# A vision tower on one core: image step reordered into 12 runs of one tile shape, router product a step later, keys doubled by DMA, expert weights and gathers earlier

### Which function is being tuned?

```python
# tokens: x is (32, 3, 256, 256)
gray = einsum('bchw,c->bhw', x, w)
edge = abs(conv3x3(gray, scharr)).sum(axis=1) / 2          # two filters
h = concatenate([cls_tok, edge], axis=1)                   # 257 rows of 256
# attention, 16 heads of 16, on a layer norm of h
u, v, q, k = split(silu(layernorm(h) @ W1 + b1), 4)
attn = silu(einsum('bhqd,bhkd->bhqk', q, k)) / S
h = h + layernorm(einsum('bhqk,bhkd->bqhd', attn, v) * u, gamma, beta) @ W2 + b2
# experts, on a layer norm xf of h
ri = concatenate([xf, mean, std, min, max, l2, near_zero_share], -1)
probs = softmax(gelu(ri @ r1_w.T + r1_b) @ r2_w.T)         # 32 experts, top 2
xe = xf[idx]                                               # cap rows for each expert
gate, up = split(einsum('eci,eji->ecj', xe, w_up), 2)
ye = einsum('ecj,eoj->eco', silu(gate) * up, w_down)
out = zeros.at[idx].add(w * ye) + shared groups of the same form (a_up, a_down)
return h + out
```

### Which lines change?

TensorE's list for a step is put in another order, so that pieces of one tile shape stand together in 12 runs where there were 16. The router's product and its statistics rows are made a step later (f = n - 3), and each engine's list follows. PSUM banks and the waits that guard them are assigned anew. The keys were doubled into 32-row groups by two stream shuffles on VectorE and then split; now they are split at half the size, copied in place, and the other halves are moved by eight DMAs of 16 partitions each. The mean's square moves to ScalarE, and the added epsilons and two scaled statistics move to GpSimd. In the expert loop the third and fourth pieces of an expert's weights are split earlier, and rows are gathered three experts ahead in the issue order instead of two. The two buffers of rows stay, and so do the waits that guard them. The lists of ScalarE, VectorE and SyncE for an image step are reordered in the same way as TensorE's; of those lists only TensorE's is shown.

```diff
-        mom = s1("mom", [P, 3, 2])
+        mom = s1("mom", [P, 2, 2])
         ones = s1("ones", [P, 1])
+        ks = s1("ks", [P, 2, 2, D], f32r)
...
-        BANK = {"A0": 1, "A1": 0, "B0": 1, "B1": 1, "B2": 1, "B3": 1, "B4": 1, "D3": 0}
+        BANK = {"A0": 0, "B0": 1, "B1": 1, "B2": 1, "B3": 1, "B4": 0, "D3": 0}
...
+        def conv_bank(m, hf):
+
+            return ps_f[hf == 1 and m != 1]
...
-            return ps_f[m >= NB - 2]
+            return ps_f[1] if m >= NB - 3 else ps_av[0]
...
-            def proj_q(n, b):
+            def proj_q(b):
                 pe.wait_ge(xt_done, b + 1)
-                if n == -1:
-                    pe.wait_ge(abs_done, 3)
                 feature_rows(bank("B1"), 2 * D, qk_ps)
 
             def proj_k(b):
                 pe.wait_ge(qk_act, 2 * b + 1)
                 feature_rows(bank("B2"), 3 * D, qk_ps)
 
-            def proj_u(b):
-                pe.wait_ge(qk_act, 2 * b + 2)
...
+            def proj_u(n, b):
+                if n == -1 or not has(b + 1):
+                    pe.wait_ge(qk_act, 2 * b + 2)
+                else:
+                    pe.wait_ge(abs_done, 2 * b + 4)
                 feature_rows(bank("B3"), 0, uv_ps)
 
             def proj_v(b):
-                pe.wait_ge(uv_act, 2 * b + 1)
+                if b == 0:
+                    pe.wait_ge(abs_done, 4)
+                elif b == 1:
+                    pe.wait_ge(abs_done, 5)
+                else:
+                    pe.wait_ge(h2_done, b - 1)
...
+                    wait(pe, pre_done, m - 2)
...
             def proj_out_first(d):
                 pe.wait_ge(zt_done, d + 1)
+                out_half(ps_av[1][:, 0:WO], 0)
+
+            def square_sums(d):
+                pe.wait_ge(ysum_done, d + 1)
                 if has(d + 1):
                     pe.wait_ge(clt_out, d + 2)
                 else:
                     pe.wait_ge(cls_kept, NB)
-                out_half(ps_av[1][:, 0:WO], 0)
...
-                if has(c):
-                    cls_scores(c)
+                f = n - 3
                 if has(a):
-                    conv(n, a, 0)
-                if has(e):
-                    router_turn(e)
-                if has(c):
-                    cls_turn(c)
+                    conv(a, 0)
+                if has(f):
+                    stats_turn(f)
                 if has(b):
                     rows_turn(n, b)
                 if has(c):
+                    cls_scores(c)
                     score(r, c, 0)
+                if has(f):
+                    router_pre(f)
+                if has(b):
+                    proj_q(b)
+                if has(c):
+                    cls_turn(c)
+                if has(e):
+                    router_turn(e)
+                if has(d):
+                    square_sums(d)
+                if has(c):
+                    score(r, c, 1)
+                if has(b):
+                    proj_k(b)
                 if has(d):
                     proj_out_first(d)
-                    square_sums(d)
-                if has(b):
-                    proj_q(n, b)
-                if has(d):
                     proj_out_last(d)
                 if has(c):
-                    score(r, c, 1)
+                    score(r, c, 2)
                     weighted(c, 0)
-                if has(b):
-                    proj_k(b)
-                if has(c):
-                    score(r, c, 2)
                 if has(a):
-                    conv(n, a, 1)
+                    conv(a, 1)
                 if has(c):
                     weighted(c, 1)
+                    score(r, c, 3)
+                    class_share(c, 0).then_inc(av_full, 1)
+                    class_share(c, 1)
                 if has(b):
-                    proj_u(b)
-                if has(c):
-                    class_share(c, 0).then_inc(av_full, 1)
-                    score(r, c, 3)
-                    class_share(c, 1)
-                if has(e):
-                    stats_turn(n, e)
-                if has(b):
+                    proj_u(n, b)
                     proj_v(b)
                 if has(c):
                     weighted(c, 2)
                     weighted(c, 3)
-                if has(e):
+                if n == NB - 1:
+                    stats_turn(e)
                     router_pre(e)
...
+                def mean_squares():
+                    act.wait_ge(w2_ps, d + 1)
+                    wait(act, mom_step, d)
+                    nc.scalar.activation(mom[:, 0, :], psx[:, 1:3, D], ACT.Square, scale=1.0 / D).then_inc(mean_sq, 1)
...
-                def double_k():
-                    dve.wait_ge(q_ready, b + 1)
-                    shuffled(kn, 2 * b + 2, k_dup)
-
-                def stack_k():
-                    flat_k = kd[(r + 1) % 2][:, :, :, :].rearrange("p e t q -> p (e t q)")
-                    flat_d = dup[:, :, :, :].rearrange("p e t q -> p (e t q)")
-                    dve.wait_ge(k_dup, b + 1)
-                    nc.vector.tensor_copy(flat_k, flat_d).then_inc(k_hi, 1)
+                def split_k():
+                    dve.wait_ge(qk_act, 2 * b + 2)
+                    wait(dve, k_ready, 128 * b)
+                    wait(dve, scores, 4 * (b - 1))
+                    nc.vector.tensor_copy(ks[:, 0, :, :], kn[:, :, :]).then_inc(k_hi, 1)
                     dve.wait_ge(k_hi, b + 1)
-                    nc.vector.scalar_tensor_tensor(flat_k, flat_k.bitcast(f32), cst[:, CUP:CUP + 1], flat_d,
-                                                   ALU.mult, ALU.add).then_inc(k_ready, 1)
+                    nc.vector.tensor_tensor(ks[:, 1, :, :], kn[:, :, :], ks[:, 0, :, :].bitcast(f32), ALU.subtract).then_inc(k_split, 1)
+                    nc.vector.tensor_copy(kd[b % 2][:, 0, :, :], ks[:, 0, :, :].bitcast(f32))
+                    dve.wait_ge(k_split, b + 1)
+                    nc.vector.tensor_copy(kd[b % 2][:, 1, :, :], ks[:, 1, :, :].bitcast(f32)).then_inc(k_own, 1)
...
                 def moments():
 
-                    dve.wait_ge(w2_ps, d + 1)
-                    nc.vector.tensor_copy(mom[:, 0, :], psx[:, 1:3, D]).then_inc(mom_step, 1)
-                    dve.wait_ge(mom_step, 3 * d + 1)
-                    nc.vector.scalar_tensor_tensor(mom[:, 1, :], psx[:, 1:3, D], -1.0 / (D * D), mom[:, 0, :], ALU.mult, ALU.mult).then_inc(mom_step, 1)
-                    dve.wait_ge(mom_step, 3 * d + 2)
-                    nc.vector.scalar_tensor_tensor(mom[:, 2, :], psx[:, 1, WO:WO + 2], 1.0 / D, mom[:, 1, :], ALU.mult, ALU.add).then_inc(mom_step, 1)
-                    dve.wait_ge(mom_step, 3 * d + 3)
-                    nc.vector.tensor_scalar(ve["z"][:, :], mom[:, 2, :], 0.0, LN_EPS * S * S, ALU.max, ALU.add).then_inc(ve_z, 1)
+                    dve.wait_ge(mean_sq, d + 1)
+                    wait(dve, ve_z, d)
+                    nc.vector.scalar_tensor_tensor(mom[:, 1, :], psx[:, 1, WO:WO + 2], 1.0 / D, mom[:, 0, :], ALU.mult, ALU.subtract).then_inc(mom_step, 1)
...
-            def rsqrt(k, ready, done, m):
+            def rsqrt(k, var, least, eps, ready, padded, done, m):
                 pool.wait_ge(ready, m + 1)
+                if least is None:
+                    nc.gpsimd.tensor_scalar(ve[k][:, :], var, eps, None, ALU.add).then_inc(padded, 1)
+                else:
+                    nc.gpsimd.tensor_scalar(ve[k][:, :], var, least, eps, ALU.max, ALU.add).then_inc(padded, 1)
+                pool.wait_ge(padded, m + 1)
                 nc.gpsimd.tensor_tensor(rs[k][:, :], ve[k][:, :], n05[:, 0:2], ALU.pow).then_inc(done, 1)
...
+                def other_k():
+                    sp.wait_ge(k_own, b + 1)
+                    for j in range(4):
+                        for e in range(2):
+                            to, of = 32 * j + 16 * (1 - e), 32 * j + 16 * e
+                            sp.dma_start(kd[b % 2][to:to + 16, e, :, :].bitcast(f32), ks[of:of + 16, 1 - e, :, :].bitcast(f32)).then_inc(k_ready, 16)
...
+                if has(b) and n < 0:
+                    other_k()
+                if has(e):
+                    store_xf(e)
+                if grayed(gm):
+                    store_gray(sp, gm)
+                if grayed(gm + 1) and gm + 1 > AHEAD:
+                    load_x(sp, gm + 1)
+                if has(f):
+                    store_pre(f)
+                if has(b) and n >= 0:
+                    other_k()
...
                 split_down(n, r, 0)
+                split_up(n + 1, 1 - r, 2)
                 if there(n):
                     gate(n, r, 2)
-                split_up(n + 1, 1 - r, 2)
                 weigh(n - 1, 1 - r, 1)
                 turned_hi(n + 1, 1 - r)
+                split_up(n + 1, 1 - r, 3)
                 if there(n):
                     gate(n, r, 3)
-                split_up(n + 1, 1 - r, 3)
...
+                down_lo(n, r, 0)
                 hidden(n, r, 2)
-                down_lo(n, r, 0)
                 hidden_lo(n, r, 2)
```

(201 more changed lines are left out.)

105 lines of the change are left out of this document (52 added, 53 removed).

### What does the profiler show before the change?

One profiled execution on the slowest core, in us unless ns is written; L12 is line 12 of the kernel. 1 busy time (PEld: TensorE's weight loads), 2 busy tenths in 40 slices (PEclk: granted clock), 3 DMA queues, 4 the chain that ended last, 5 costly groups with the idle time before them and its releaser, 6 DMA issues. The chain is left out here.

```text
span 1398.7 us, 33022 instructions
## 1 busy us (share of the span) xinstructions
PE 1218.6 (87%) x12021; PEld 1028.3 (74%) x12021; DVE 1161.0 (83%) x3004; ACT 881.7 (63%) x1544; POOL 489.7 (35%) x494
## 2 busy tenths in 40 slices
PE   4699999999999999999852434699999999999996
PEld 2477777777777777777532333699999999999996
DVE  5689999999999999998788789677777877777773
ACT  1478888888888888888832543455555555555552
POOL 1023333333333333333212000344545554455443
PEclk9799999999999999999965556899999999999998
DMA  9444455445445554541404100455665566556642
GB/s 249 112 126 119 124 142 136 116 132 143 136 115 133 139 136 114 138 116 36 152 18 96 1 0 0 142 157 154 179 190 155 154 189 180 157 154 193 174 117 26
DMA packets 128330, 176.57 MB, mean 126 GB/s; under 512 B 19962, under 2 KB 116620, under 8 KB 124108
## 3 DMA queue, kind: packets, MB, share of 16 engines
q1 hardware_dynamic: 110796, 153.67, 36.7%
q0 software_dynamic: 17408, 21.25, 9.5%
HBM read 133.72 MB, written 41.15 MB: 125 GB/s over the span
## 5 line engine op out<-in xcount | busy, mean ns | idle before, releaser
L866 ACT ACTIVATE at<-ps_s 128x1024 f32<-128x1024 f32 x256 | 249.5, 1035 | 20.0 <-PE ps_s L570 19.9
L2461 POOL DMA_INDIRECT out_rows<-ye,slot_token x96 | 151.2, 1575 | 230.2 <-ACT ye L2306 212.2
L252 PE MATMUL ps_s<-xet,whi 128*128 128x322 f32 x640 | 206.3, 322 | 11.1 <-DVE wlo L2376 9.6
L254 PE MATMUL ps_s<-xet,whi 128*128 128x322 f32 x640 | 199.4, 312 | 0.0
L253 PE MATMUL ps_s<-xet,wlo 128*128 128x322 f32 x640 | 198.9, 311 | 0.0
L2275 ACT ACTIVATE sg<-ps_s 128x322 f32<-128x322 f32 x160 | 70.5, 440 | 172.8 <-PE ps_s L254 172.8
L2376 DVE TENSOR_TENSOR wlo<-raw,whi 128x640 fp32r<-128x640 f32 x192 | 153.9, 817 | 2.3 <-ACT whi L2285 1.3
L2359 DVE TENSOR_TENSOR hm<-ps_s,sg 128x322 f32<-128x322 f32 x128 | 63.3, 494 | 99.6 <-ACT sg L2275 97.6
L252 PEld LDWEIGHTS ps_s<-xet,whi 128*128 128x128 f32 x640 | 121.7, 190 | 19.3 <-issue 15.8
L252 PE MATMUL psx<-whi,hs 128*128 128x256 f32 (+1 forms) x480 | 134.5, 280 | 0.6 <-issue 0.3
L253 PE MATMUL psx<-whi,hs 128*128 128x256 f32 (+1 forms) x480 | 134.5, 280 | 0.0
(11 more groups left out here) (391 smaller groups left out, 3368.4 us busy)
## 6 DMA issues: line engine op xcount, KB each, us to landing
raw<-in_wexp SPq DMA_DIRECT2D x32, 1280.0 KB, 6.5
halo<-gray_dram SPq DMA_DIRECT2D x96, 288.0 KB
xb<-in_x SPq DMA_DIRECT2D x64, 384.0 KB, 4.6
raw<-in_wexp SPq DMA_DIRECT2D x32, 640.0 KB, 8.1
gray_dram<-g SPq DMA_DIRECT2D x32, 256.0 KB, 3.3
out_rows<-h SPq DMA_DIRECT2D x64, 128.0 KB, 1.8
token_rows<-xf SPq DMA_DIRECT2D x64, 128.0 KB, 2.4
pre_dram<-pre SPq DMA_DIRECT2D x30, 128.0 KB, 6.7
```

The costliest lines, as they stand in the source:

```text
L252: nc.tensor.matmul(o, lh, rh, start=first, stop=False)
L254: return nc.tensor.matmul(o, lh, rl, start=False, stop=last)
L866: nc.scalar.activation(at[:, t, 2 * i:2 * i + 2, :, 0:R].rearrange("p j k q -> p (j k) q"), ps_s[i][:, :, :, :].rearrange("p j k q -> p (j ...
L2461: nc.gpsimd.indirect_dma_start(out=out, out_offset=bass.IndirectOffsetOnAxis(ap=slot_token[0:w, 3 * m + st:3 * m + st + 1], axis=0), in_=y ...
```

### How long did it take before?

| | before |
|---|---|
| time, median of 3 runs | 1399.3 us (1398.76 to 1401.44) |
| the profiled execution | 1400.5 us, span 1398.7 us |
| TensorE busy | 1218.6 us (87%) |
| VectorE busy | 1161.0 us (83%) |
| ScalarE busy | 881.7 us (63%) |
| GpSimd busy | 489.7 us (35%) |
| one step in the steady image stage | 20.0 us (15 steps in 300 us) |
| VectorE in 15 such steps: shuffles of k / copy to kd / low part of kd | 20.9 / 10.3 / 19.3 us |

### Faster or slower?

Run time went down by 2.8%.

The changed kernel takes 1360.36 us (median of 4 runs, 1360.01 to 1362.71) against 1399.39 us for the kernel before on the same chip: a ratio of 0.972, 95% interval 0.9707 to 0.9732, or 39.0 us less. The forecast was 1375 us, within 1360 to 1393.

What follows compares the result with a forecast made beforehand. The prediction took TensorE to set the pace, so only its doing or waiting less saves time: 1399.3 - 19 (borders) - 6 (expert stage) + 1 (end) = 1375 us, 8 times in 10 between 1360 and 1393.

Steps and rivals of the forecast that it cites:

- Borders between tile shapes: Image stage, TensorE: four fewer changes of tile shape in each of some 31 full steps, 0.15 us each, saving 19 us.
- VectorE's relief: Image stage: work leaving VectorE (95% busy to under 90%) only buys slack the new order needs; counted as nothing.
- One step's rest at the end: End of image stage: router rows come a step later, so one step's rest may cost 1 or 2 us.
- The expert stage: Expert loop: low weight halves sooner save perhaps half of TensorE's 9.6 us wait, earlier gathers 1 or 2; 6 together.
- The way to the other side: Image steps: keys' in-order DMA queue and new rhythm add 0.9 us waiting each, about 1403 us; slower given 0.08.
- a better fit of the image stage's new order: Image stage: possible extra gain that the range allowed for, with no size of its own.

### Why was the prediction near on the image stage and too small on the expert stage?

The kernel took 39.0 us less, 1360.4 us instead of 1399.4, from two parts. With the image changes alone it took 16.6 us less; the reordered expert weights alone took 24.4 us off the kernel before (the two add to 41.0, and with the spread of the runs that is near the 39.0 of both). The main cause of the outcome is the second: in nearly every one of the 32 experts TensorE stood still for the low half of a weight piece that VectorE delivered late, and with the splits in their new places that gap was gone and the expert step fell from about 15.4 us to 14.8 us. The forecast had priced this gap at about 5 us, and that is the step that failed.

- *Borders between tile shapes: TensorE loses time where it goes over to matmuls of another tile shape, and there are four such borders fewer in 31 steps at 0.15 us, 19 us.* Right in mechanism, and right in size by luck. The steady step went from 20.06 to 19.44 us, and the last weighted sum came 19.7 us earlier. But the traces count 14 borders in a step before and 11 after, three fewer and not four; and each costs about 0.20 us and not 0.15, as the first matmul of the other shape starts about 0.09 us late and the next another 0.10 late. The forecast had taken the middle of 0.1 to 0.2 us, where the two delays add up to the upper end. 3 x 0.20 x 31 = 18.6 us, so the two errors nearly cancel. That the borders are the cost was shown by adding two: one small matmul moved between two full-tile projections made every step 0.48 us longer, about 0.19 us a border beside the matmul's own slot.
- *VectorE's relief counts nothing by itself, it buys slack that the new order needs.* Right as a term, and stronger as a condition than the forecast told. Relief without the new order (key shuffles cut short in the kernel before) moved nothing: ratio 0.9996. But the changed kernel with 1.5 us of shuffles a step put back on VectorE took 17.5 us more: its steps took 19.9 us, since TensorE then waited 0.46 us a step for the residual, and its last weighted sum came at 687.1 us, against 671.0 in the changed kernel and 690.7 before. So most of the gain needs both changes.
- *One step's rest at the end, 1 or 2 us.* Too small: from the last weighted sum to the first turn of gathered rows it takes 197.8 us instead of 194.0, 3.8 us more. In all traces with the old image order this stretch takes 193.7 to 194.7 us, in all with the new one 195.8 to 197.8. What makes it longer was not tried.
- *The expert stage: half of a wait of 9.6 us, and 1 or 2 us for the gathers, 6 us together.* This term measured 24.2 us by the traces. It failed twice. First, the profile's row of TensorE's waits for the weights (9.6 us in 30 waits of 0.3 to 0.4 us) was taken as the time lost. It counts from the modelled end of the matmul before, 0.31 us after its start, while these matmuls start every 0.15 us; by the starts each gap cost 0.52 us and the late start behind it another 0.10, so 0.62 x 30 = 18.6 us. Second, "perhaps half" was a guess without a row: with the weights' splits moved, the low halves came early enough for the whole gap to go. The remaining 6 us are put down to the ragged steps of up to 16.3 us in which gathered rows came late. The earlier gathers alone took 5.9 us off, with every steady step then at 15.3 to 15.4 us; but the weights alone made those waits go as well, so in the changed kernel the gathers seem to add nothing: from the first turn of gathered rows to the end it takes 489.8 us, and in the kernel before with the weights' order alone it takes 489.3. How the weights' order made the late rows go was not tried; the gathers were issued no further ahead of their use with it.
- *The way to the other side: the keys' transfers hold up an in-order queue.* It did not come about, and it was real. With the same eight transfers ahead of the image load in the old order the kernel took 1420.8 us, 21.9 us more than before, as they hold SyncE's queue for 5.75 us of a step. The change puts the image load ahead of them.

The forecast of 1375 us lay 15 us above the measured time, and its lower bound of 1360 just held it. That it did is luck too: the range was left open for a better fit of the image stage's new order, while the missing time came from the expert stage (24.2 us for 6), less about 3 us lost at the end of the image stage.

### What carries over to other kernels?

When TensorE is the pace, take what a wait costs it from the starts of its matmuls, gap less the usual spacing, plus the slower one behind; the row of waits showed half of it here (9.6 of 18.6 us). A reordering and a relief can each be worth nothing or a loss by themselves and pay together, so look at which engine has how much slack at the place where the new order asks for its result, and not at its busy share. Put small transfers behind the loads that others wait for when they share one issuing queue.

### What did the runs show of the hardware that was not expected?

- Going over to another tile shape cost about 0.20 us in both kernels at 256 columns and a granted clock of 1.00: 0.21 us from the last full-tile matmul to the first of another shape, and on the way back 0.22 to 0.23 us from the first full-tile matmul to the second, where full-tile matmuls otherwise follow each other every 0.12 us. Three borders fewer saved 0.62 us a step, two more cost 0.48 us.
- A single 32x128 matmul between full-tile ones costs 0.50 us, while the same matmul beside the scores of its own tile shape cost nearly nothing: from the scores' start to the second full-tile matmul behind them pass 1.02 us in the changed kernel, with two such matmuls in the run, and 1.00 us with one of them taken out.
- A transfer of 16 partitions and 32 KB holds SyncE's queue for about 0.72 us (eight in 5.75 us), though it is a small one: each of the two parts of an image's load, 384 KB, holds it for 0.54 us (1.07 us for both). The eight came to over a quarter of the step.
